# Where a recommender kernel puts its Gram products: per-bank slots between lookups, or one block a chunk

### What does this kernel compute?

```python
e = jnp.stack([tbl_0[ids[:, 0]], ..., tbl_26[ids[:, 26]]], axis=1)        # (2048, 27, 128)
dot_products = jnp.einsum('bnd,bmd->bnm', e, e)
r, c = np.tril_indices(27, k=-1)
z = dot_products[:, c, r]                                                 # (2048, 351)
h = jnp.concatenate([z, dense_ctx], axis=1)
h = jnp.maximum(h @ W_top1 + b_top1, 0.0)                                 # 512
h = jnp.maximum(h @ W_top2 + b_top2, 0.0)                                 # 256
y = h @ W_top3                                                            # 1
```

### What was edited?

The eight Gram groups of a PSUM bank become sixteen, so a half has two banks of 128 matmuls where it had four of 64. The Grams of the second half of the chunk before and those of the first half of this chunk are put directly one behind the other, right behind layer three, where before they were spread over the two half chunks. Layer three moves from 0.92 of the half to its end. For the first chunk the first half's Grams stand at 0.08. The order of the last half chunk is rewritten as well: no interleaving is left in it, and the splits of the chunk before stand behind the last store of Grams.

```diff
-T_PER_BANK = 8
+T_PER_BANK = 16
...
 EARLY_UNITS = 28
-GRAMS_FROM, GRAMS_TO = 0.08, (0.64, 0.94)
+FIRST_GRAMS = 0.08
 SPLIT_FROM, SPLIT_TO = 0.25, 0.60
 LAYERS = ("layer1", "layer2", "layer3")
-LAYERS_AT = (0.66, 0.80, 0.92)
+LAYERS_AT = (0.66, 0.80, 1.0)
...
+def together(events, at):
+    return [(at, event) for event in events]
...
     if h == 1:
         return merged(spread([("unit", c + 1, u) for u in range(EARLY_UNITS)]), spread(gathers_of(c, 1), offset=0.6),
-                      spread(grams_of(c, 0), GRAMS_FROM, GRAMS_TO[h]))
-    events = [spread([("unit", c, u) for u in range(EARLY_UNITS, N_UNITS)]), spread(gathers_of(c, 0), offset=0.6),
-              spread(grams_of(c - 1, 1), GRAMS_FROM, GRAMS_TO[h])]
+                      together(grams_of(c, 0), FIRST_GRAMS if c == 0 else 0.0))
+    events = [spread([("unit", c, u) for u in range(EARLY_UNITS, N_UNITS)]), spread(gathers_of(c, 0), offset=0.6)]
     if c > 1:
         events.append(spread(splits_of(c - 2), SPLIT_FROM, SPLIT_TO))
         events.append(list(zip(LAYERS_AT, layers_of(c - 2))))
-    return merged(*events)
+    return merged(*events, together(grams_of(c - 1, 1), 1.0))
...
 def last_order():
 
     c = N_CHUNKS - 1
-    order = merged(spread(gathers_of(c, 1), offset=0.9), spread(grams_of(c, 0), 0.0, 0.4),
-                   spread(splits_of(c - 1), 0.45, 0.9))
-    first, *others = layers_of(c - 1)
-    order += grams_of(c, 1) + [("store", c, 1), first, ("load", c, None)] + others
-
-    return order + splits_of(c) + layers_of(c)
+    order = grams_of(c, 0) + gathers_of(c, 1) + grams_of(c, 1) + [("store", c, 1)] + splits_of(c - 1) + [("load", c, None)]
+    return order + layers_of(c - 1) + splits_of(c) + layers_of(c)
```

### Where does the old version spend its time?

How to read it: one execution, slowest core, us unless ns; L and a number is a source line. 1 busy time by engine, 2 the same in 40 slices (tenths; PEclk the granted TensorE clock), 3 DMA queues, 4 the chain that set the end, 5 groups by cost and what they waited for, 6 DMA issues and landing times.

```text
span 602.1 us, 15500 instructions
## 1 busy us (share of the span) xinstructions
PE 428.1 (71%) x6208; PEld 377.6 (63%) x6208; DVE 242.9 (40%) x754; ACT 165.5 (27%) x311; POOL 249.4 (41%) x263
## 2 busy tenths in 40 slices
PE   3524769375785885868875687668886688869787
PEld 3413768275674774757665576557776577759665
DVE  5414966134432333532364225443244324634100
ACT  2302423022221222222332132222322223324432
POOL 6775625626334335254355325553333443540000
PEclk9555898777767897787999689986978789988988
DMA  8953530504015231052214232151311522142130
GB/s 201 228 128 89 158 80 25 145 22 113 23 27 131 48 80 39 19 134 58 74 37 100 59 75 64 36 132 40 78 38 32 132 58 71 37 108 51 35 66 1
DMA packets 69393, 46.29 MB, mean 77 GB/s; under 512 B 53379, under 2 KB 57859, under 8 KB 69329
## 3 DMA queue, kind: packets, MB, share of 16 engines
q1 hardware_dynamic: 59543, 28.21, 19.8%
q0 software_dynamic: 8192, 16.79, 11.4%
q10 hardware_dynamic: 1594, 0.31, 0.3%
HBM read 39.53 MB, written 5.76 MB: 75 GB/s over the span
## 4 chain that ended last, share of the span: by engine, by line
PE 62%; issue 22%; another core or an unknown queue 7%; DVE 6%; ACT 2%; DMA 1%; SPq 0%; ACTq 0%; DVEq 0%
PE lookup_ps L510 33%; PE gram_ps L529 14%; PE gather_ps L495 5%; PE layer_ps L546 5%; PE layer_ps L558 4%; DVE one_hot L755 4%; PE layer_ps L566 1%; DVE table_lo L762 1%; DMA emb<-tbl 1%; ACT z L659 0%; ACT h_rest L659 0%; DVE w_lo L796 0%; ACT z_hi L636 0%; ACT emb L622 0%
## 5 line engine op out<-in xcount | busy, mean ns | idle before, releaser
L465 POOL DMA_INDIRECT rows<-tbl,index x256 | 248.6, 971 | 290.3 <-PE gather_ps L495 167.9
L755 DVE TENSOR_SCALAR one_hot<-ids_all,row_number 125x256 fp32r<-125x256 int32 x712 | 218.3, 367 | 302.2 <-PE lookup_ps L510 242.2
L510 PE MATMUL lookup_ps<-one_hot,table_hi 125*128 125x256 f32 x704 | 225.9, 345 | 54.1 <-DVE one_hot L755 27.2
L510 PE MATMUL lookup_ps<-one_hot,table_lo 125*128 125x256 f32 x704 | 207.5, 319 | 1.4 <-issue 1.4
L510 PEld LDWEIGHTS lookup_ps<-one_hot,table_hi 125*128 125x128 f32 x704 | 161.3, 229 | 67.3 <-issue 54.1
L529 PE MATMUL gram_ps<-emb 128*26 128x27 f32 x4096 | 88.3, 203 | 107.8 <-issue 106.3
L510 PEld LDWEIGHTS lookup_ps<-one_hot,table_lo 125*128 125x128 f32 x704 | 162.4, 231 | 1.4 <-issue 1.2
L529 PEld LDWEIGHTS gram_ps<-emb 128*26 128x26 f32 x4096 | 64.8, 115 | 134.3 <-issue 128.6
L628 ACT ACTIVATE emb<-lookup_ps 128x256 f32<-128x256 f32 x88 | 60.9, 692 | 113.4 <-PE lookup_ps L510 75.1
L297 ACT COPY gram<-gram_ps 128x216 f32<-128x216 f32 x64 | 21.7, 338 | 165.0 <-PE gram_ps L529 123.3
L622 ACT ACTIVATE emb<-gather_ps 128x512 f32<-128x512 f32 x64 | 44.0, 688 | 77.5 <-PE gather_ps L495 46.5
(11 more groups left out here) (36 smaller groups left out, 99.8 us busy)
## 6 DMA issues: line engine op xcount, KB each, us to landing
ids_all<-lookup_ids SPq DMA_DIRECT2D x44, 256.0 KB
gram_dram<-gram SPq DMA_DIRECT2D x62, 87.8 KB
emb<-tbl SPq DMA_DIRECT2D x11, 448.0 KB
rows<-tbl,index POOLq DMA_INDIRECT x256
z<-gram_dram SPq DMA_DIRECT2D x14, 117.0 KB
ids_all<-lookup_ids SPq DMA_DIRECT2D x8, 128.0 KB
z<-gram_dram SPq DMA_DIRECT2D x7, 91.0 KB
emb<-w SPq DMA_DIRECT2D x3, 192.0 KB
```

The costliest lines, as they stand in the source:

```text
L465: pool.indirect_dma_start(rows[k][:, j * DIM:(j + 1) * DIM], None, tables[f], bass.IndirectOffsetOnAxis(index[p][:, h, f:f + 1], 0)).then_ ...
L510: last = nc.tensor.matmul(lookup_ps[(p * N_LOOKUP + k) % LOOKUP_BANKS], table[:, k, row, :], one_hot[u % UNIT_RING][:, r, :], start=(row = ...
L755: last = nc.vector.tensor_scalar(one_hot[u % UNIT_RING][:, r, :], table_ids, row_number[0:LOOKUP_PARTS, row:row + 1], None, ALU.is_equal)
```

### How long did it take before?

| what | value |
|---|---|
| time, median of 3 runs | 605.21 us (604.38 to 609.92) |
| profiled execution, its own time | 603.96 us |
| its span | 602.1 us |
| mean granted TensorE clock | 0.824 of full speed |
| TensorE matmul busy | 428.1 us (71%) |
| VectorE busy | 242.9 us (40%) |
| ScalarE busy | 165.5 us (27%) |
| GpSimd busy | 249.4 us (41%) |
| chain that ended last: TensorE, "issue" | 62%, 22% |

### What happened to the run time?

The edit cost 2.4% of the run time.

The changed kernel took 626.94 us (median of 10 runs, 617.70 to 635.44) against 606.66 us (602.87 to 610.27) of the kernel before on the same chips: 1.0235 times as long, with a 95% interval of 1.0180 to 1.0289. The ratio is taken over undisturbed runs alone, so it is smaller than the quotient of the two medians. The profiled execution had a span of 614.8 us against 602.1 us, 12.7 us more, at a mean granted clock of 0.803 against 0.824.

The account below looks back on a forecast made before the run. The prediction took TensorE to bound the kernel where the change acts. From 605 us it took 80 for Grams and added 28 for lookups and 5 for the rewritten end: 558 us, range 525 to 594 us.

Parts of the forecast that it names:

- the step that failed: Grams in the loop: one block per chunk takes 13 us, saving 11 us a chunk, with 28 us returning in lookups.
- VectorE's rate: Lookups without Grams between: VectorE needs 0.62 us a unit against TensorE's 0.47, costing about 4 us a chunk, 28 in all.
- The place of the stalls: TensorE's idle time before Grams, 107.8 us in all, comes where GpSimd issues gathers.
- the rewritten end: Last half chunk: the splits stand behind the last Grams, which may cost 5 us.
- instructions that arrive late: TensorE's stalls before Grams, nearly all "issue", were read as instructions arriving late while gathers run.
- strongest objection: Gram block: instructions used faster than fetched, 9.3 us for 64 in part; about 625 us; slower by over 1%: chance 0.11.
- 13 us for a block of 512 Grams: Gram block of a chunk: two runs of 256 are 10 us, gathers and stores may make it 14; 13 taken.
- the Grams' saving of 80 us: Grams over seven chunks: 11 us saved a chunk, about 80 us in all.

Follow-up runs that it names:

- run 182: Not a follow-up run: "run" is a verb here; the piece of 256 Grams near the end had run 182 Grams before its stall of 1.84 us.

### Why was the prediction wrong?

The prediction said 558 us; the kernel took 626.9 us, where 606.7 us was the time before.

The main cause of the slower time is the Gram block. With the block alone undone, its Grams spread over the half chunks again and everything else of the change kept, the kernel took 608.6 us, against 609.9 us of the kernel before on that chip (both spread over 3 to 4%, so about 1% may be left). With plain DMAs in place of the gathers, the same undoing took 33 of the 50 us away that the change costs there. Two things make it a loss: it gains little because stalls move, and it brings stalls of its own.

The first is the step that failed: the prediction took the Grams' stalls away with the Grams, and let only 28 us come back, by VectorE's rate in the lookups; what would stand in the gathers' stretches in place of the Grams was put at nothing. The place of the stalls was read rightly: with plain DMAs in place of the indirect gathers the kernel before took 387.1 us in place of 609.4, and its Grams waited 7.6 us in place of 107.8. But the stalls are not the Grams' own. With the Grams gone from these stretches, lookups stand in them and stall there: TensorE's idle time while gathers are issued fell from 70.4 to 14.2 us before Grams and rose from 14.0 to 48.2 us before lookups. Over the whole run Grams became 69 us cheaper, lookups 64 us and layers 20 us dearer, so the 28 us that were to come back, 33 with the rewritten end, are 83 us. It takes gathers and block together: the block raised the lookups' time from 193.2 to 267.5 us with the gathers, and not at all without them (164.6 and 161.4 us). VectorE's rate is not the main part of it: with half of VectorE's work taken away the kernel still took 614.9 us, and with eight one-hot buffers 618.9 us, where lookups waited 68 us for ScalarE instead. That the stalls under gathers are instructions that arrive late, as the prediction read them, is not borne out either: of the long stalls of the kernel before, only 4 of 37 end 1.2 to 2.2 us after a packet of instructions has landed, as nearly all of the block's do.

The second was held against the forecast as its strongest objection, and came true by its time (about 625 us), in part by luck: the block uses instructions faster than they are fetched. I took 13 us for a block of 512 Grams, from a piece of 256 near the end that took 5.06 us with one stall of 1.84 us. The blocks of the loop took 14.4 to 22.1 us, and 11.0 to 18.4 us with plain DMAs. That short piece had run 182 Grams before its stall; without gathers a block of 512 in the loop has two stalls of over 1 us, and four where the loop jumps back in it. Without gathers the change costs 50.1 us (387.1 to 437.2 us), 48.6 us of it in the Grams, and every one of the 21 stalls of over 1 us before Grams from 85 us on ends 1.3 to 2.0 us after a packet of 16384 bytes of instructions has landed. Once a block has stalled, such packets land 3.7 to 4.6 us apart, and TensorE starts 250 to 256 weight loads and matmuls between two of them. The objection's own mechanism, 64 Grams at the pace of 9.3 us in part of each block, was seen only at the start, where gathers were still under way: the first 64 Grams of a block took 5.2 to 5.9 us there, and 0.9 us with plain DMAs. The Trainium skill, in "Runtime: NRT & Kernel Launch", section "Instruction fetch mechanics", says that each engine's instruction memory is refilled in blocks of 16 KiB, 256 instructions, and calls the cost of crossing one "mostly hidden". The size agrees with the 16384 bytes of the packets. That it is mostly hidden does not hold for Grams: at 13 ns for a matmul and its weight load, 128 pairs use up a block in about 1.7 us, while the stalls between are 1.3 to 4.2 us.

The smaller terms: the Grams' saving of 80 us measured 69. The 5 us for the rewritten end are near the 3.7 us by which the wait of layer one for the splits rose (from 1.9 to 5.6 us).

What stays open is how GpSimd's gathers stall the other engines. That TensorE's signals come late is read from single waits in the trace, and it is not shown that this is the way. The plain DMAs took away three things at once: the indices, the scattered rows, and some two fifths of the time that GpSimd spends on each (0.55 to 0.61 us in place of 0.97 to 0.99). Which of them it is was not tried. Also not separated is what the larger banks, the place of layer three and the new end each have of the 17 us that are left without gathers (403.9 against 387.1 us).

### What carries over to other kernels?

A stall in a group of instructions belongs to it only if it goes along when the group is moved. Here the stall belonged to the time in which gathers were issued, and moving the Grams out of it handed it to the lookups; to price such a move, ask what will stand in the stalled stretch instead. And a long row of very short instructions is priced by how fast its instructions arrive, not by a short piece that ran at full speed: with plain DMAs the small matmuls spread between long ones cost 57.4 us in all, the same ones in blocks of 512 cost 106.0 us.

### What did the runs show of the hardware?

- 256 gathers on GpSimd, busy for 249 us, cost a kernel of 609 us some 220 us: with plain DMAs of the same number and size of packets it took 387 us, and its mean granted clock was 0.969 in place of 0.824.
- TensorE's instructions came in packets of 16384 bytes, and in a row of small matmuls a stall ended 1.3 to 2.0 us after a packet landed. From one landing to the next TensorE started 250 to 256 weight loads and matmuls there in 3.7 to 4.6 us, where 128 pairs ran through in 1.7 us. The loop's jump back cost 3.6 to 4.2 us in the block and 3.58 us before a lookup when it was moved there. The same section of "Runtime: NRT & Kernel Launch" in the Trainium skill says that a taken branch to a target outside what has been fetched stalls for the fetch; the trace agrees, and gives the price.
- While GpSimd issued gathers, the record of a semaphore that TensorE raised came 8.05 us after the end of the matmuls that raised it (258.59 us for transposes that ended at 250.54 us). Matmul ends are modelled, so it isn't shown whether the signal or the matmul was late.
